# A transpose moved from the matrix engine to transfers, and the order of work around it, in an attention and soft-mixture layer

## The diff under test

- g is transposed by 8 DMA transposes in each block, issued by SyncE once v is made; TensorE's 32 transposes and ScalarE's 4 copies of a block go.
- The output groups come ahead of the state's update; VectorE's additions to S are spread between its norms, the copy of S to bf16 waits for them, and TensorE waits for the scores' eviction only after the products with S.
- mu times ln_beta is multiplied by VectorE and summed by TensorE once, and VectorE adds that row to the logits (into `lgs`), in place of a ninth matmul in each logits group.
- The group vgamma comes behind g.
- At the start, the stores of the first weight halves and the load of mu wait for the two W2 matrices; mu's normalisation moves into block 0.
- In the final part, z is added in PSUM by a matmul with the identity, the exponentials are scaled ahead of their transposes, moments are taken from PSUM by VectorE's statistics, GpSimd makes three small operations per tile, and ScalarE writes all tiles; the gathers start earlier.

The diff, cut to its core:

```diff
             rstd_z(b, 1)
             rstd1(b, 2)
-            rstd_z(b, 2)
             if b < last:
                 g.wait_ge(v_su, 16 * (b + 1))
                 g.wait_ge(pe_o, 8 * (b + 1))
                 g.dma_start(out=Sbf[:, :, :], in_=S32[:, :, :]).then_inc(d_s, 16)
...
+        g.wait_ge(pe_sl, 4 * nblk)
...
+            if b % 4 == 0:
+                g.wait_ge(pe_l1, b // 4 + 1)
             load_in(b)
-        g.wait_ge(pe_l2, 4)
-        for b in range(4, nfb):
-            load_in(b)
...
+        for tile in range(nft):
+
+            i = tile % 8
+            g.wait_ge(v_fv, tile + 1)
+            seq(g.tensor_tensor(out=fin[:, i, 4:5], in0=fin[:, i, 1:2], in1=ceps[:, tile:tile + 1], op=ALU.add))
+            own()
+            seq(g.tensor_tensor(out=fin[:, i, 5:6], in0=fin[:, i, 4:5], in1=cm05[:, :], op=ALU.pow))
+            own()
+            g.tensor_scalar(out=fin[:, i, 6:7], in0=fin[:, i, 0:1], scalar1=fin[:, i, 5:6], scalar2=-1.0,
+                            op0=ALU.mult, op1=ALU.mult).then_inc(p_fr, 1)
...
+        def turn_g(b):
+
+            s.wait_ge(a_g, 8 * (b + 1))
+            s.wait_ge(pe_v, 8 * (b + 1))
+            for dk in range(NCH):
+                s.dma_start_transpose(out=g_tm[:, :, dk * 128:(dk + 1) * 128], in_=g_fm[:, dk, :]).then_inc(d_gt, 16)
...
+        s.wait_ge(d_t, 32)
         for n in (K0, K1, V0, V1):
             wait_half(s, n)
             store_w(n)
-        s.wait_ge(d_t, 32)
+        s.dma_start(out=muf16, in_=mu_in).then_inc(d_mu, 16)
...
             if b < last:
+                turn_g(b)
                 for h in range(4):
                     load_w(10 * (b + 1) + h)
...
-        def g_transposes(b):
-            for jt in range(NT):
-                p = bank16(take(("gt", b, jt), a_gt, NT * b + jt + 1))
-                for dk in range(NCH):
-                    mm = t.transpose(p[:, dk * 128:(dk + 1) * 128], g_fm[:, dk, jt * 128:(jt + 1) * 128], ident[:, :])
-                mm.then_inc(pe_gt, 1)
...
         def s_groups(b):
-            t.wait_ge(a_gt, NT * (b + 1))
+            t.wait_ge(d_gt, 16 * 8 * (b + 1))
...
             for ti in range(NT):
-                t.wait_ge(v_sc, NT * b + ti + 1)
...
+                    t.wait_ge(v_sc, NT * b + ti + 1)
                     for jt in range(ti + 1):
...
-                p = bank(take(("lg", b, ti), a_exp, NT * b + ti + 1))
+                p = bank(take(("lg", b, ti), v_lg, NT * b + ti + 1))
                 for dc in range(NCH):
-                    t.matmul(p[:, 0:EA], z_f[:, ti, dc * 128:(dc + 1) * 128], mu_a[:, dc, :], start=(dc == 0), stop=False)
-                t.matmul(p[:, 0:EA], ones[0:1, :], bmu[0:1, :], start=False, stop=True).then_inc(pe_lg, 1)
+                    mm = t.matmul(p[:, 0:EA], z_f[:, ti, dc * 128:(dc + 1) * 128], mu_a[:, dc, :],
+                                  start=(dc == 0), stop=(dc == NCH - 1))
+                mm.then_inc(pe_lg, 1)
...
-                vgamma_groups(b)
...
+            if b == 0:
+                t.wait_ge(a_mu, 1)
+                p = bank(take(("mu", 0), v_mu, 1))
+                for kc in range(NCH):
+                    mm = t.matmul(p[:, 0:ES], ones[:, :], musq[:, kc, :], start=(kc == 0), stop=(kc == NCH - 1))
+                mm.then_inc(pe_pro, 1)
             g_groups(b)
+            if b > 0:
+                vgamma_groups(b)
...
-            if b < last:
-                g_transposes(b)
             score_groups(b)
+            o_groups(b)
             if b < last:
                 s_groups(b)
-            o_groups(b)
...
-                t.wait_ge(v_w, tile - 2)
+                t.wait_ge(a_fo, tile - 2)
             for dvh in range(2):
                 sl = slice(dvh * 512, (dvh + 1) * 512)
+                p = bank(2 + 2 * (tile % 3) + dvh)
+                t.matmul(p, ident[:, :], zin[b][:, ti, sl], start=True, stop=False)
                 for ec in range(2):
-                    mm = t.matmul(bank(2 + 2 * (tile % 3) + dvh), eT[tile % 4][:, ec * 128:(ec + 1) * 128], so[:, ec, sl],
-                                  start=(ec == 0), stop=(ec == 1))
-            mm.then_inc(pe_fo, 1)
+                    mm = t.matmul(p, eT[tile % 4][:, ec * 128:(ec + 1) * 128], so[:, ec, sl], start=False, stop=(ec == 1))
+                mm.then_inc(pe_fo, 1)
 
         t.wait_ge(a_so, 2)
...
-                sc.wait_ge(pe_lg, tile + 1)
-                sc.activation(out=e_t[:, ti, :], in_=bank(where[("lg", b, ti)])[:, 0:ES], func=AF.Exp,
+                sc.wait_ge(v_lg, tile + 1)
+                sc.activation(out=e_t[:, ti, :], in_=lgs[:, ti, :], func=AF.Exp,
...
-        def gt_out(b):
-            for jt in range(NT):
-                sc.wait_ge(pe_gt, NT * b + jt + 1)
-                sc.copy(out=g_tm[:, jt, :], in_=bank16(where[("gt", b, jt)])).then_inc(a_gt, 1)
-
...
         def final_out(tile):
-            sc.wait_ge(v_nm, tile // 2 + 1)
+            sc.wait_ge(p_fr, tile + 1)
...
-            sc.activation(out=out_f[tile % 8], in_=w_f[tile % 8], func=AF.Identity, scale=fin[:, tile % 8, 5:6],
+            po = psum[:, 2 + 2 * (tile % 3):4 + 2 * (tile % 3), :].rearrange("p a b -> p (a b)")
+            sc.activation(out=out_f[tile % 8], in_=po, func=AF.Identity, scale=fin[:, tile % 8, 5:6],
                           bias=fin[:, tile % 8, 6:7]).then_inc(a_fo, 1)
...
-        def s_add(b):
-            if b > 0:
+        def s_add(b, lo, hi):
+            if b == last:
+                return
+            if b > 0 and lo == 0:
                 v.wait_ge(d_s, 16 * b)
-            for m in range(16):
...
+                    logits_out(b, ti)
+            if b < last:
+                for ti in range(lo, hi):
+                    logits_out(b, ti)
+
+        def logits_out(b, ti):
+            v.tensor_tensor(out=lgs[:, ti, :], in0=bank(where[("lg", b, ti)])[:, 0:ES], in1=bmu[:, :],
+                            op=ALU.add).then_inc(v_lg, 1)
 
...
             if b < last:
-                s_add(b)
-            o_out(b, 0)
-            for ti in range(NT):
-                first_norm(b, ti)
-                if ti + 1 < NT:
-                    o_out(b, ti + 1)
-                if ti > 0:
-                    second_norm(b, ti - 1)
-                residual(b, ti)
-                if b == last and ti >= 2:
-                    lengths(last, ti - 2, ti - 1)
-            if b < last:
+                o_out(b, 0)
+                first_norm(b, 0)
+                o_out(b, 1)
+                residual(b, 0)
+                first_norm(b, 1)
+                o_out(b, 2)
+                second_norm(b, 0)
+                o_out(b, 3)
+                s_add(b, 0, 4)
+                residual(b, 1)
+                s_add(b, 4, 8)
+                second_norm(b, 1)
+                s_add(b, 8, 12)
+                first_norm(b, 2)
+                s_add(b, 12, 16)
+                residual(b, 2)
+                first_norm(b, 3)
+                second_norm(b, 2)
+                residual(b, 3)
                 acc_add(b, 0)
-            second_norm(b, 3)
-            if b < last:
+                second_norm(b, 3)
                 for jt in range(1, NT):
                     acc_add(b, jt)
...
+        def e_scale(tile):
+
+            b, ti = divmod(tile, NT)
+            if ti == 0:
+                v.wait_ge(d_zi[b], 32)
+            v.tensor_scalar(out=ein[b][:, ti, :], in0=ein[b][:, ti, :], scalar1=crc[:, tile:tile + 1], scalar2=None,
+                            op0=ALU.mult).then_inc(v_es, 1)
+
+        for tile in range(3):
+            e_scale(tile)
...
-            v.scalar_tensor_tensor(out=w_f[i], in0=po, scalar=crc[:, tile:tile + 1], in1=zin[b][:, ti, :],
-                                   op0=ALU.mult, op1=ALU.add, accum_out=fin[:, i, 0:1]).then_inc(v_w, 1)
...
+            for dvh in range(2):
+                v.wait_ge(pe_fo, 2 * tile + dvh + 1)
+                seq(v.bn_stats(out=bnb[:, tile % 2, 6 * dvh:6 * dvh + 6], in_=bank(2 + 2 * (tile % 3) + dvh)))
             own()
...
+            v.bn_aggr(out=fin[:, tile % 8, 0:2], in_=bnb[:, tile % 2, :]).then_inc(v_fv, 1)
+
+        for tile in range(nft):
+            final_moments(tile)
+            if tile + 3 < nft:
+                e_scale(tile + 3)
```

More of the change, by code:

```diff
@@ L130, in build_nc @@
     mu_a = sb("mu_a", [128, NCH, EA], BF16)
-    bmu = sb("bmu", [1, EA], BF16)
+    bmu = sb("bmu", [128, ES], F32)
     ident = sb("identS", [128, 128], BF16)
@@ L179, in build_nc @@
     mrow = vgb[:, 0:ES]
+    lgs = at_s[:, :, :].rearrange("p a b -> p (a b)").bitcast(F32).rearrange("p (t e) -> p t e", e=ES)
     S16 = S32[:, :, :].rearrange("p a b -> p (a b)").bitcast(BF16)
@@ L216, in build_nc @@
     z16 = z_t[:, :, :].rearrange("p a b -> p (a b)")
-    zin16 = [S16[:, i * 4096:(i + 1) * 4096] for i in range(4)] + [x16, hB[:, :], hA16, v16]
+    zin16 = [a[:, i * 4096:(i + 1) * 4096] for a in (S16, ring16) for i in range(4)]
```

(179 more changed lines are left out.)

23 lines of the change are left out of this document (2 added, 21 removed).

## The computation

```python
q = gelu(x @ W1q + b1q) @ W2q + b2q          # k and v alike
scores = tril(q @ k.T) / sqrt(1024 * 2048)    # causal, no softmax
x = layernorm(x + layernorm(scores @ v) * ln_w + ln_b)

xn = layernorm(x) * ln_gamma + ln_beta
logits = unit(xn) * scale @ unit(mu)          # 16 experts x 16 slots = 256 columns
dispatch = softmax(logits over tokens)
combine = softmax(logits over the 256 slots)
slot_in = dispatch.T @ xn
slot_out = gelu(slot_in @ w1[e] + b1[e]) @ w2[e] + b2[e]    # each expert on its 16 slots
out = layernorm(x + combine @ slot_out)
```

## Baseline

| | before |
|---|---|
| median of 3 runs | 2120.03 us (2096.02 to 2458.56) |
| the profiled execution's own time | 2097.23 us |
| span of the profile (slowest core) | 2095.7 us, cores 2081.8 to 2095.7 us |
| TensorE busy | 1966.8 us, 94% |
| VectorE, ScalarE, GpSimd busy | 50%, 31%, 21% |
| mean granted TensorE clock | 0.972 on this core |
| DMA queues: hardware, software | 44.4% and 25.0% of the 16 engines' time |
| chain that ended last, by engine | TensorE 78%, VectorE 7%, DMA 5% |

### Its profile

How to read it: one execution, slowest core, us unless ns; L and a number is a source line. 1 busy time by engine, 2 the same in 40 slices (tenths; PEclk the granted TensorE clock), 3 DMA queues, 4 the chain that set the end, 5 groups by cost and what they waited for, 6 DMA issues and landing times.

```text
span 2095.7 us, 31022 instructions; the slowest of 8 cores (2081.8 to 2095.7 us)
## 1 busy us (share of the span) xinstructions
PE 1966.8 (94%) x10691; PEld 943.8 (45%) x10691; DVE 1043.1 (50%) x1678; ACT 650.1 (31%) x1034; POOL 438.2 (21%) x493
## 2 busy tenths in 40 slices
PE   5698999999999999999999999999999999999564
PEld 2343444445454444445444444445454444444321
DVE  0218273654728173654728173654728273654547
ACT  2132314142332314142332314142331414141347
POOL 0022212130222212130222212030222212031431
PEclk9899999999999999999999999999999999999687
DMA  9983869787686869787686728385572729377476
GB/s 165 229 227 103 210 127 230 146 201 150 166 167 163 199 129 229 146 201 152 167 165 159 191 98 231 106 193 154 119 227 63 200 92 236 106 196 242 156 281 242
DMA packets 129207, 364.80 MB, mean 174 GB/s; under 512 B 71808, under 2 KB 71952, under 8 KB 101664
## 3 DMA queue, kind: packets, MB, share of 16 engines
q1 hardware_dynamic: 120160, 274.43, 44.4%
q0 software_dynamic: 8896, 88.38, 25.0%
HBM read 313.79 MB, written 65.01 MB: 181 GB/s over the span
## 4 chain that ended last, share of the span: by engine, by line
PE 78%; DVE 7%; DMA 5%; issue 4%; ACT 2%; POOL 2%; SPq 1%; another core or an unknown queue 1%; DVEq 0%; ACTq 0%; POOLq 0%
PE ps L622 22%; PE ps L665 11%; PE ps L692 10%; PE ps L707 9%; PE ps L644 7%; DMA wring<-wd 4%; PE ps L681 3%; PE ps L709 3%; PE ps L740 3%; PE ps L755 3%; DVE accs L1122 2%; PE ps L774 1%; DVE o_t L1163 1%; PE ps L673 1%
## 5 line engine op out<-in xcount | busy, mean ns | idle before, releaser
L622 PE MATMUL ps<-x_fm,wring 128*128 128x512 bf16 x3072 | 672.5, 381 | 33.6 <-DMA x_fm<-xT 22.5
L622 PEld LDWEIGHTS ps<-x_fm,wring 128*128 128x128 bf16 x3072 | 300.6, 98 | 401.3 <-issue 43.8
L895 ACT ACTIVATE hA<-ps,colsS 128x512 bf16<-128x512 f32 x256 | 175.9, 687 | 807.3 <-PE ps L622 807.3
L1191 DVE TENSOR_SCALAR n<-ps,nsq,dbb 128x1 f32<-128x1 f32 x64 | 17.8, 277 | 480.2 <-PE ps L741 480.2
L707 PE MATMUL ps<-Sbf,hA 128*128 128x512 bf16 x960 | 226.8, 379 | 0.0
L644 PE MATMUL ps<-hA,wring 128*128 128x512 bf16 x1024 | 226.2, 382 | 0.0
L665 PE MATMUL ps<-wring,hB 128*128 128x512 bf16 x1024 | 223.8, 379 | 0.0
L372 POOL TENSOR_SCALAR rst<-mv 128x1 f32<-128x1 f32 x64 | 77.6, 1212 | 639.0 <-DVE mv L1132 637.8
L692 PE MATMUL ps<-v_tm,hB 128*128 128x512 bf16 x960 | 209.6, 379 | 0.0
L366 POOL TENSOR_TENSOR x_tm<-x_tm,lnbS 128x1024 f32<-128x1024 f32 x64 | 148.3, 2348 | 205.8 <-DMA x_tm<-x 205.8
L1115 DVE TENSOR_TENSOR S<-ps,S 128x512 f32<-128x512 f32 x224 | 154.9, 692 | 42.4 <-PE ps L692 42.4
(11 more groups left out here) (181 smaller groups left out, 1810.8 us busy)
## 6 DMA issues: line engine op xcount, KB each, us to landing
wring<-wd SPq DMA_DIRECT2D x150, 1024.0 KB, 14.0
x_tm<-x SPq DMA_DIRECT2D x64, 512.0 KB, 11.5
Sbf<-S POOLq DMA_DIRECT2D x15, 2048.0 KB, 14.4
x_fm<-xT POOLq DMA_DIRECT2D x16, 1024.0 KB, 11.6
zdram<-z_t SPq DMA_DIRECT2D x64, 256.0 KB, 5.9
wd<-wring SPq DMA_DIRECT2D x10, 1024.0 KB, 13.0
w1eb<-w1e POOLq DMA_DIRECT2D x16, 512.0 KB, 21.1
w2eb<-w2e POOLq DMA_DIRECT2D x16, 512.0 KB, 25.6
```

Of the source, the lines that this page charges most:

```text
L622: mm = t.matmul(p, w[:, kc, (m % 4) * 128:(m % 4 + 1) * 128], src_x[:, kc, :], start=(kc == 0), stop=(kc == NCH - 1))
L895: sc.activation(out=dst[:, m, :], in_=bank(where[(kind, b, m)]), func=AF.Gelu, bias=bias[:, m:m + 1]).then_inc(done, 1)
```

## On the chip

The edit saved 3.9% of the run time.

The changed kernel took 2025.23 us (median of 4 runs, 2023.15 to 2037.77), against 2118.25 us before (median of 4 runs, 2096.02 to 2458.56). The ratio is 0.961 with a 95% interval of 0.952 to 0.970. The profiled execution took 2023.32 us, against 2097.23 us before: 73.9 us less. In some executions of each kernel one die, or some of its cores, showed a lower granted clock and took longer (2458.56 us before), so the slowest executions are left out of the ratios and stages are compared on core 5, whose clock was 0.974 before and 0.979 to 0.982 after the change and in the first three experiments.

A forecast was written before the change was run, and what follows sets the result against it. TensorE was taken to bound the blocks, busy 90% or more in all middle slices. 2097 - 39 (blocks) - 12 (start) = 2046 us, plus 6 us for new waits: 2052 us predicted, range 2022 to 2092.

The forecast's parts named there:

- Removed work: In the blocks: g's transposes and four bias matmuls leave TensorE, 2.6 us a block, about 39 us over 15 blocks.
- g's transposes: In every block on TensorE: removing the transposes of g saves 1.79 us.
- The bias matmuls: In every block on TensorE: removing four bias matmuls saves 0.21 us each.
- No wait for the turned g: In the blocks: transfers land in about 5 us behind over 20 us of slots, scores and output, so no wait.
- New waits: Allowance of 6 us for waits that the change might open, added to the summed time of 2046 us.
- the strongest way to the other side: In each block: z some 8 us later delays M's second half on SyncE's queue; g waits 3 us, about 2098 us.
- Start: At the start: second W2 matrix lands some 12 us sooner with 4 MB of stores and mu behind it; 12 us gained.
- The limit named: At the start: the second W2 matrix, landing 63.5 us after its issue, becomes the next limit.
- The final part: After the blocks: counted as nothing; early gathers and fewer ScalarE squares against more TensorE matmuls and a longer chain per PSUM pair.
- The 64 matmuls for z: In the final part: TensorE gets 64 more matmuls at up to 468 ns, 30 us.
- a longer chain over VectorE, GpSimd and ScalarE: In the final part: each PSUM pair waits for a longer chain over these three engines; no size given.
- The 10 us that the early gathers were to give back: In the final part: starting the gathers early gives back about 10 us.

The follow-up runs named there:

- the first three experiments: Changed kernel with one part undone each: g transposed on TensorE, 2070.60 us; bias row added on TensorE, 2061.20 us; vgamma ahead of the keys' group, 2053.13 us.

## Afterwards

### Why the prediction was right, and where its terms were off

The direction was right, and 2025 us lies inside the range of 2022 to 2092 us, but only 3 us from its lower edge: the likeliest case was 2052 us. The main cause of the gain is the work and the waits that left TensorE in the blocks, which it bounds. On core 5 the blocks went from 1754.4 to 1698.6 us, and behind block 0 TensorE has no wait left in them. The 55.8 us were split by undoing one part at a time: with g transposed on TensorE again the blocks took 26.1 us more, with the bias row added by TensorE again 17.3 us more, and with the group vgamma ahead of the keys' group again 12.4 us more, which makes 55.8 us. That the sum comes out so exactly is chance; on three other cores it is within 3 us of the gain.

**Removed work, 39 us forecast, 43.4 us measured.** The mechanism held. g's transposes were sized right (1.79 us a block forecast, 26.1 / 15 = 1.74 us measured). The bias matmuls were under-sized: the forecast took the 0.21 us that the chain gives each of them, 0.84 us a block, and 1.24 us came back. A piece of a chain is the time for which that instruction was the last one running; what it does to its neighbours is read from the distance between the groups' starts, 1.22 us with it and 0.90 without.

**vgamma, not counted.** This is the term that the sum lacked, and the largest part of its error. Its wait was short and came in every block from 1 on, because VectorE finished the sum that vgamma reads just as TensorE arrived. A middle block of the kernel before, core 5 (in brackets TensorE's idle time and what ended it):

```profile
1034.56 0.59 PE L718 MATMUL ps<-accs,onesS 128*128 128x512 bf16 x2 [0.49 <-DVE accs L1126]
```

Behind g the same group has 14 us more, and TensorE did not wait for it again. Undoing that alone cost 12.4 us: 9.5 us of waits, and for the most of the rest the overlap of two matmuls that each wait breaks.

**No wait for the turned g.** Right behind block 0, where TensorE waits 3.3 us for it, but with less room than was thought. The forecast gave the transfers "over 20 us" of other work and about 5 us to land, by the landing times of z's transposes; in blocks 1 to 8 the eight transfers took 20.7 to 22.0 us to be handed over by SyncE's queue and 2.5 us more to land, and 25.9 us were there. With the update ahead of the output again TensorE waited 128.3 us for g, its granted clock fell to 0.67 in the wait, and the profiled run took 2203.64 us. So the new order gains little or nothing by itself, and without it the transfers would have made the kernel slower than before. By the figures of the Trainium skill, DMA: Bandwidth & Descriptors, section Latency and other measured facts (261 GB/s for a DMA transpose with a non-contiguous middle dimension, about 350 to 400 GB/s for a contiguous one), the 1.05 MB would take an estimated 3 to 4 us and fit in either order; measured were 1.05 MB in 10.4 us in block 9 and in 20.9 us in block 8, 101 and 50 GB/s, and the measurement decides.

**New waits, 6 us allowed; and the strongest way to the other side.** That was a wait of g, 3 us a block, for the second half of the folded matrix M: its load stands behind the stores of z on SyncE's queue, and z was to come some 8 us later. The wait did not come, because z came hardly later: the stores ahead of that load ended 5.9 us ahead of the small keys' group before (a middle block of core 5: 1029.06 and 1034.99) and 4.8 us ahead of it after (1110.44 and 1115.28). In that block of the changed kernel the load is issued at 1110.53 us; with 10.4 us, the median, it lands at an estimated 1120.9, and g needs it at about 1123, half of g's 13.8 us behind 1116.08. It was close to 2 us, and TensorE has no wait for a weight half on record in the blocks.

**Start, 12 us forecast.** It gave 4.3 to 10.1 us by core. The limit named was right: the W2 matrices are what TensorE waits for now (13.7 us). But with the stores and mu behind them the second one came only 0.7 us sooner on core 5 (60.8 us after its issue, not 61.5); this is the part of the term that was over-sized. Of the rest, most is mu's chain of square and matmul, which no longer stands ahead of the products of W2: on core 5 they began 4.6 us after their data before (at 71.04, with the load issued at 4.9 us) and 0.3 us after them now (at 66.06). The products themselves took 30.5 us, not 28.4. No kernel was run that undoes the start alone.

**The final part, counted as nothing.** From the last keys' group to the end it gained -1.0 to 0.9 us on cores 4 to 7, as forecast, and 10.7 to 14.3 us on cores 0 to 3. From its first transposes on it became shorter on both: 75.9 us instead of 80.6 on core 5, and 73.5 instead of 86.5 on core 1. But on cores 4 to 7 a standstill of TensorE of 6.8 to 8.1 us has come just ahead of it (the section on the hardware, below). The groups by line on core 5 from 1945 to 2022 us (busy us, mean ns, idle before), with z's matmuls in L870 and the experts' in L872, which before took 42.0 us at 468 ns each on core 1:

```profile
L872 PE MATMUL ps<-b2vS,zg_t 128*128 128x512 bf16 x128 | 39.9, 394 | 0.0
L1025 ACT ACTIVATE Sbf<-ps,fin 128x1024 f32<-128x1024 f32 x16 | 19.3, 1204 | 9.9 <-POOL fin L471 9.9
...
L870 PE MATMUL ps<-S,identS 128*128 128x512 bf16 x32 | 13.0, 408 | 5.2 <-ACT zg_t L1018 4.9
...
L870 PE MATMUL ps<-wring,identS 128*128 128x512 bf16 x32 | 12.1, 377 | 6.3 <-ACT zg_t L1018 5.8 <-issue 0.3
```

The 64 matmuls for z cost 25.1 us of TensorE, not the 30 forecast, and the others 39.9; the granted clock was 0.93 from 1945 to 2016 us, against 0.78 on core 1 from 2023 to 2090 us before. ScalarE, freed of the squares, now waits for GpSimd instead; a longer chain over VectorE, GpSimd and ScalarE is what the forecast had. The 10 us that the early gathers were to give back are a wait of core 1, 9.1 us in the final part before, which is gone after; core 5 had no such wait before and gained nothing from it. That the gathers were its cause is not shown, as the profile names no releaser. No kernel was run that undoes this part alone.

### What to carry to other kernels

Where one engine is busy all the time, price a removed instruction by the distance between its neighbours' starts, and count the short waits that come once in every block: each costs its length and the overlap of the matmuls around it. Work given to transfers is free only as long as other work covers the time to hand them over, not only the time to land: look at the queue that issues them, at its worst block, before choosing the order around them. Here a wait that this opened on TensorE cost twice, once as time and once as clock.

### What had not been expected of the hardware

The eight transposes of a block were handed over in 10.1 to 11.0 us in block 0 and from block 9 on, and in 20.7 to 22.0 us in blocks 1 to 8. One transfer takes 1.24 us (median of 120) on SyncE's queue and up to 12.7 us. Blocks 1 to 8 are those in which GpSimd's queue also carries the experts' casting loads, which land after some 20 us; that this is the reason was not tried.

Ahead of the final part, three engines stand still at once on cores 4 to 7 of the changed kernel. The timeline of core 5 (start us, us, engine, line; in brackets the idle time before and what ended it):

```profile
1937.88 0.39 PE L859 MATMUL ps<-mu_a,hotS 16*128 16x512 bf16 x1
...
1944.68 0.59 ACT L1011 CAST b2vS<-ps 128x512 bf16<-128x512 f32 x1 [17.37 <-remote]
1944.86 0.69 DVE L1339 CAST b2vS<-ps 128x512 bf16<-128x512 f32 x1 [11.99 <-remote]
```

The experts' last matmul is over at 1938.3 us, but ScalarE and VectorE, which copy the experts' results, go on only 6.4 us later, both at nearly the same time, and the profile names no releaser. On cores 0 to 3 of the same run TensorE waits 1.2 us there. With g transposed on TensorE again, which leaves this part as it is, it was the other way round: 2.3 to 7.9 us on cores 0 to 3, and 1.2 us on cores 4 to 7. So this wait moves between the cores from run to run, and one core of one run does not show what the final part is worth. Core 1 of the kernel before shows one like it (ScalarE and VectorE, 7.6 and 6.4 us, until about 2022 us). What held them is open.
